# Edges ordered by quarter of their destination, and edge pairs sharing a step with half a node unit

## The diff under test

The edges are put in slots by quarter of the destination (12,500 nodes each) and relation: eight classes. The four quarters are ordered by their number of edges, and all 50,000 edges are placed ahead of the edge stage, with another scheme (windows of two tiles a class; columns, turn, pieces). There are still 200 pairs, 50 for each quarter, and now 100 node units, 25 a quarter. One program of steps takes the place of the two stages: the steps up to 53 hold one edge pair each, the later ones one pair and half a node unit as long as there are both (units begin at step 58, pairs end at 199), and then units alone. A unit's `agg` rows are loaded when 50 + 2n pairs have been scattered. Equal destinations are added within two tiles instead of four. In the shared steps each of the pair's PSUM results has one bank instead of two, the gate products have two banks instead of three, and the square root and reciprocal are done for four pairs at a time.

```diff
-BLOCKS = 4
 ROWS = 125
-COLS = EDGES // BLOCKS // ROWS
-QUAD = 4
-SAME_BLOCKS = QUAD * (QUAD + 1) // 2
-BATCH = 4
+COLS = EDGES // ROWS
+GROUP = 100
+COL_GROUPS = COLS // GROUP
+QUARTERS = 4
+QROWS = NODES // QUARTERS
+CLASSES = NUM_REL * QUARTERS
+PAIRS = -(-(EDGES + QUARTERS * (PAIR - 1)) // (2 * PAIR)) * 2
+SAME_BLOCKS = 3
+WINDOWS = 2 * CLASSES
+WV = PARTS * WINDOWS
+BATCH = 10
-UNITS = -(-NODES // UNIT)
+QUARTER_UNITS = -(-QROWS // UNIT)
+UNITS = QUARTERS * QUARTER_UNITS
+QUARTER_PAIRS = PAIRS // QUARTERS
+NB = QUARTER_PAIRS + 4
+N0 = NB + 4
...
+    def both(self):
+        return self.about >= NB
+    def bank(self):
+        return 0 if self.both else self.odd
+    def unit(self):
+        return At(self.j, self.u // 2 - N0 // 2, self.unroll // 2, self.near // 2)
...
-        B_T, B_P, B_H, B_M, B_G = (bank[0], bank[1], bank[2:4], bank[4:6], bank[6:8])
-        N_X1, N_C, N_X2, N_Y = (bank[1], bank[2:5], bank[5], bank[6:8])
+        B_T, B_H, B_M, B_G = (bank[0:2], bank[2:4], bank[4:6], bank[6:8])
+        N_C, N_X, N_Y = (bank[1:4:2], bank[5], bank[7])
+        RUN = dict(loops=((16, 40), (72, 184), (216, 248)), unroll=8)
+        LAST = N0 + 2 * UNITS + 10
...
# SyncE
-            sp.wait_ge(scattered, 32 * PAIRS)
+                if not at.odd:
+                    k = at.unit + 2
+                    if k.within(UNITS):
+                        row = first_row(mybir.EngineType.SP, k)
+                        sp.wait_ge(scattered, 32 * min(QUARTER_PAIRS + 2 * k.n, PAIRS) if isinstance(k.n, int)
+                                   else 32 * PAIRS if at.about >= PAIRS else (QUARTER_PAIRS + 2 * k.n) * 32)
...
+                        sp.dma_start(agg_in[0:UR, k.slot(2), :, :],
+                                     unit_view(agg, row)).then_inc(agg_loaded[k.slot(2)], 16)
...
# ScalarE
+            def both_step(at):
+                k, half = at.unit, at.odd
+                high_s(at)
+                gate(k, 3 * half)
+                gate(k, 3 * half + 1)
+                if not half:
+                    high_rows(k + 1)
+                normalise(at + 1)
+                high_h(at - 1)
+                gate(k, 3 * half + 2)
+                tanh_cell(k, half)
+                counts(at - 3)
+                high_m(at - 2)
+                summed_copy(at - 4)
+                if half:
+                    relu_2(k - 1)
+                else:
+                    relu_1(k - 1)
+                if at.about % 4 == NB % 4:
+                    roots(at + 2, 4)
...
# VectorE, ahead of the edge stage, for each i of COL_GROUPS and n of 40 batches
+            def lanes(n):
+                wait_from(dve, cols_done, n - HOT_SLOTS + 1)
+                nc.vector.tensor_tensor(hot_lane[:, n % HOT_SLOTS, :, :], iota_lane[:, :, :],
+                                        lane16[:, n * BATCH:(n + 1) * BATCH].unsqueeze(1).to_broadcast([ROWS, P, BATCH]),
+                                        ALU.is_equal).then_inc(lane_ready, 1)
...
# VectorE, shared step
+            def both_step(at):
+                k, half = at.unit, at.odd
+                leads = at.leads()
+                await_statistics(leads[0])
+                low_m(at - 3)
+                result(k - 2 if half else k - 3, 1 - half)
+                low_s(at)
+                if half:
+                    split_1(k - 1)
+                else:
+                    split_2(k - 2)
+                cell_of(k, half)
+                equal(at - 2)
+                if not half:
+                    low_rows(k + 1)
+                low_h(at - 1)
+                hidden(k, half)
+                marked(at - 3)
+                hidden_hi(k, half)
+                equal_before(at - 2)
+                hidden_lo(k, half)
+                rows_to(at - 3)
+                for e in leads:
+                    spread_of(e)
+                    statistics(e + 1)
+                if at.about % 4 == NB % 4:
+                    inverse(at + 2, 4)
+                    shifts(at + 2, 4)
...
# TensorE
+            def columns(n):
+                for c in range(BATCH):
+                    last = nc.tensor.matmul(E_COLS[n % 3][:, c * WV:(c + 1) * WV], hot_lane[:, n % HOT_SLOTS, :, c],
+                                            win_parts[:, i % 2, :, :, b * BATCH + c].rearrange("p n w -> p (n w)"),
+                                            start=True, stop=True)
...
+            def sums(k):
+                pe.wait_ge(m_ready, k.n + 1)
+                pe.wait_ge(same_ready, k.n + 1)
+                wait_from(pe, summed_ready, k.n if k.both else k.n - 1)
+                for to in range(2):
...
+            def both_step(at):
+                k, half = at.unit, at.odd
+                rel_of = relations(at)
+                turn_s(at)
+                chunk(k, 3 * half)
+                chunk(k, 3 * half + 1)
+                layer_h(at - 1, rel_of.get(1))
+                chunk(k, 3 * half + 2)
+                layer_m(at - 2, rel_of.get(2))
+                if half:
+                    mlp2(k - 1)
+                else:
+                    mlp1(k - 1)
+                mlp3(k - 2, half)
+                sums(at - 3)
```

More of the change, by code:

```diff
@@ L56 @@
 assert max(NODES.bit_length() - SRC_LOW, SRC_LOW + DST_HIGH, DST_LOW) <= 11
-BATCH = 4
-BATCHES = COLS // BATCH
+WINDOWS = 2 * CLASSES
+WV = PARTS * WINDOWS
+BATCH = 10
+BATCHES = GROUP // BATCH
 HOT_SLOTS = 4
-PLACE_FROM = [None, 8, 56, 104]
-DECODE_AT = [None, 32, 80, 128]
-assert all(DECODE_AT[b] - PLACE_FROM[b] == BATCHES - 1 for b in range(1, BLOCKS))
+HW = WINDOWS // 2
+TURNS = WV // 4
+AXIS_X = mybir.AxisListType.X
+assert BATCH * WV <= 512
+SPAN = (GROUP * ROWS + 2 * P - 2) // P + 1
+assert TILES - 1 + SPAN <= 512
+APART = 32768.0
 SPARE = 65536.0
 FAR = 1.0e6
-AGG_ROWS = (-(-(NODES + QUAD * P) // P) + 1) * P
+AGG_ROWS = (-(-(NODES + 4 * P) // P) + 1) * P
 AGG_PART = AGG_ROWS // P * D
@@ L106, in n, with about @@
         return self.j * self.unroll + self.u
+    @property
+    def about(self):
+        return self.near + self.u
     def slot(self, ring):
@@ L119, in odd, with leads, ahead @@
         return self.u % 2
+    @property
+    def both(self):
+        return self.about >= NB
+    @property
+    def bank(self):
+        return 0 if self.both else self.odd
+    @property
+    def unit(self):
+        return At(self.j, self.u // 2 - N0 // 2, self.unroll // 2, self.near // 2)
     def is_(self, n):
         return isinstance(self.j, int) and self.n == n
[L125 to L136, removed]
-    def within(self, count):
-        return not isinstance(self.j, int) or 0 <= self.n < count
+    def within(self, count):
+        return 0 <= self.about < count
+    def leads(self):
+        def ahead(n):
+            return 2 + min(4, max(0, n - (NB - 4)))
+        more = ahead(self.about) - ahead(self.about - 1)
+        return [self + (ahead(self.about) - d) for d in range(more, -1, -1)]
 def wait_from(eng, sem, value):
@@ L281, in build @@
         brel_hi = tmp("brel_hi", [2, NUM_REL * D], F16)
+        edge_i = tmp("edge_i", [GROUP, 3, COL_GROUPS, ROWS], I32)
+        edge_f = tmp("edge_f", [GROUP, 3, COL_GROUPS, ROWS])
+        half_up = tmp("half_up", [P, P], F16)
+        fold = tmp("fold", [ROWS, ROWS], F16)
+        ident16 = tmp("ident16", [P, P], F16)
+        half16 = tmp("half16", [P, 1], F16)
+        behind = tmp("behind", [GROUP, COL_GROUPS, COLS], F16)
+        over = tmp("over", [ROWS, COLS])
+        cls16 = tmp("cls16", [ROWS, COLS], F16)
@@ L542, in _ @@
-            run_steps(sp, -3, last=UNITS + 4, step=node_step, **NODE_RUN)
-            for s in range(Y_SLOTS):
-                sp.wait_ge(stored[s], 16 * len(range(s, UNITS, Y_SLOTS)))
+                    sp.wait_ge(unit_row_ready, 1)
+                if k.within(PAIRS):
+                    wait_from(sp, same_ready, k.n - 1)
+                    sp.dma_start(dst_ring[:, k.slot(2), :],
+                                 dst_rows[bass.ds(k.n * 2, 2), :].rearrange("t p -> (t p)").partition_broadcast(P)
+                                 ).then_inc(dst_loaded[k.slot(2)], 16)
@@ L546, in _ @@
+            run_steps(sp, -10, last=LAST, step=step, **RUN)
+            for b in range(Y_SLOTS):
+                sp.wait_ge(stored[b], 16 * len(range(b, UNITS, Y_SLOTS)))
         @block.gpsimd
@@ L594, in _ @@
-            run_steps(pool, -8, last=PAIRS + 5, step=step, **EDGE_RUN)
-            def node_step(at):
-                k = at - 2
-                if k.within(UNITS):
+                            out_offset=bass.IndirectOffsetOnAxis(ap=scatter_idx[:, k.slot(8), t:t + 1], axis=0),
+                            in_=summed[:, k.slot(4), t, :], in_offset=None, compute_op=ALU.add).then_inc(scattered, 16)
+                k = at + 8
+                if k.within(PAIRS):
+                    pool.wait_ge(src_loaded[k.slot(8)], 16 * (k.turn(8) + 1))
+                    wait_from(pool, normed, k.n - 7)
+                    pool.sem_inc(gathers_cleared, 1)
```

(168 more changed lines are left out.)

1077 lines of the change are left out of this document (537 added, 540 removed).

## The program it belongs to

```python
h = jnp.maximum(_layernorm(x, axis=-1), 0.0)
S = h[src]
for r in range(2):                               # two layers with the same weights, by relation
    e = relu(relu(S @ W_rel[r].T + b_rel[r]) @ W_rel[r].T + b_rel[r])
    msgs = jnp.where((rel == r)[:, None], e, msgs)
agg = jax.ops.segment_sum(msgs, dst, num_segments=n_nodes)
i, f, g, o = jnp.split(agg @ W_ih.T + b_ih + b_hh, 4, axis=-1)
c = sigmoid(i) * tanh(g)
hn = sigmoid(o) * tanh(c)
out = x + relu(relu(hn @ W1.T + b1) @ W2.T + b2) @ W3.T + b3
```

## Where the time went without the edit

| what | before |
|---|---|
| median of 3 runs | 2688.08 us |
| the profiled execution, its own time | 2666.92 us |
| its span in the profile | 2665.2 us |
| mean granted TensorE clock | 0.929 of full |
| PE busy | 2270.7 us (85%) |
| PEld (weight loads, beside PE) busy | 1487.8 us (56%) |
| DVE busy | 1859.3 us (70%) |
| ACT busy | 1661.4 us (62%) |
| POOL busy | 1117.9 us (42%) |
| DMA | 392.62 MB, mean 147 GB/s |

### One profiled run, no edit

How to read it: one execution, slowest core, us unless ns; L and a number is a source line. 1 busy time by engine, 2 the same in 40 slices (tenths; PEclk the granted TensorE clock), 3 DMA queues, 4 the chain that set the end, 5 groups by cost and what they waited for, 6 DMA issues and landing times. The chain is left out here.

```text
span 2665.2 us, 50650 instructions
## 1 busy us (share of the span) xinstructions
PE 2270.7 (85%) x14435; PEld 1487.8 (56%) x14436; DVE 1859.3 (70%) x4659; ACT 1661.4 (62%) x3695; POOL 1117.9 (42%) x909
## 2 busy tenths in 40 slices
PE   5487787788877888777778859999999999999997
PEld 2365566666666666666666725555555555555553
DVE  7465665677665666555656638888888888888886
ACT  5365666677656766655666746666666666666663
POOL 0448776777776767677777610000000000000000
PEclk9798998899988998888888979999999999999998
DMA  9975555555554545555555548888888888888776
GB/s 360 373 217 99 90 99 92 93 90 93 96 94 89 90 85 85 95 96 95 95 90 94 80 104 183 190 191 191 190 190 191 190 191 194 188 190 192 189 191 148
DMA packets 382328, 392.62 MB, mean 147 GB/s; under 512 B 259334, under 2 KB 312854, under 8 KB 376088
## 3 DMA queue, kind: packets, MB, share of 16 engines
q0 software_dynamic: 90912, 156.30, 34.6%
q1 hardware_dynamic: 288803, 234.97, 31.3%
q10 hardware_dynamic: 2516, 0.14, 0.1%
HBM read 183.79 MB, written 155.92 MB: 127 GB/s over the span
## 5 line engine op out<-in xcount | busy, mean ns | idle before, releaser
L589 POOL DMA_INDIRECT agg<-summed,scatter_idx x400 | 636.2, 1590 | 279.2 <-issue 159.1
L1170 PE MATMUL bank<-a_hi,ihT 128*128 128x512 f16 x2352 | 701.4, 380 | 28.3 <-DMA a_lo<-row_lo 28.3
L600 POOL DMA_DIRECT2D y<-in_x x98 | 84.0, 857 | 1022.9 <-DVE y L975 980.3
L571 POOL DMA_INDIRECT xg<-in_x,src_ring x400 | 396.3, 991 | 235.3 <-issue 121.2
L1170 PE MATMUL bank<-a_lo,ihT 128*128 128x512 f16 x1176 | 446.7, 380 | 0.0
L1170 PEld LDWEIGHTS bank<-a_hi,ihT 128*128 128x128 f16 x2352 | 230.5, 98 | 307.1 <-issue 30.8
L1089 PE MATMUL bank<-ident,xn 128*128 128x128 f32 x800 | 147.0, 314 | 233.4 <-ACT xn L676 187.5
L879 DVE SCALAR_TENSOR_TENSOR s_lo<-bank,s_hi 128x512 f16<-128x512 f32 x200 | 136.1, 681 | 295.4 <-ACT s_hi L652 263.4
L1105 PE MATMUL bank<-s_hi,relT 128*128 128x256 f16 x1600 | 338.4, 309 | 0.0
L1121 PE MATMUL bank<-relT,h_hi 128*128 x1600 | 333.2, 281 | 1.5 <-issue 1.3
L1089 PEld LDWEIGHTS bank<-ident,xn 128*128 128x128 f32 x800 | 101.9, 158 | 291.1 <-ACT xn L676 180.0
(11 more groups left out here) (138 smaller groups left out, 4949.4 us busy)
## 6 DMA issues: line engine op xcount, KB each, us to landing
agg<-zeros SPq DMA_DIRECT2D x24, 2112.0 KB
agg_in<-agg SPq DMA_DIRECT2D x98, 512.0 KB, 4.6
y<-in_x POOLq DMA_DIRECT2D x98, 512.0 KB, 8.1
out<-y SPq DMA_DIRECT2D x98, 512.0 KB, 7.9
dst_ring<-dst_rows SPq DMA_DIRECT2D x100, 256.0 KB
xg<-in_x,src_ring POOLq DMA_INDIRECT x400
agg<-summed,scatter_idx POOLq DMA_INDIRECT x400
src_ring<-src_slot SPq DMA_DIRECT2D x200, 1.0 KB
```

The costliest lines, as they stand in the source:

```text
L571: nc.gpsimd.indirect_dma_start(out=xg[:, k.slot(8), t, :], out_offset=None, in_=x[:, :], in_offset=bass.IndirectOffsetOnAxis(ap=src_ring[: ...
L589: nc.gpsimd.indirect_dma_start(out=agg[:, :], out_offset=bass.IndirectOffsetOnAxis(ap=scatter_idx[:, e.slot(8), t % 2:t % 2 + 1], axis=0), ...
L1170: last = nc.tensor.matmul(N_C[c % 3][:, :], lhs, rhs, start=i == 0, stop=i == len(todo) - 1)
```

## Forecast, written ahead of the run

It took PE to bound the shared steps, with DVE close, and a chain to bound pairs alone; 165 + 356 + 25 + 1590 + 319 + 25 = 2480 us, predicted as 2490 us, range 2370 to 2640.

## On the chip

Run time went down by 6.8%.

| | before | after |
|---|---|---|
| median | 2688.82 us (4 runs, 2668.82 to 2690.89) | 2503.85 us (4 runs, 2490.38 to 2506.99) |
| ratio to before, 95% interval | | 0.9321 [0.9273, 0.937] |
| span in the profile | 2665.2 us | 2499.5 us |
| PE / DVE / ACT / POOL busy | 85 / 70 / 62 / 42% | 86 / 72 / 65 / 47% |
| mean granted TensorE clock | 0.929 | 0.944 |

What follows compares the result with a forecast made beforehand.

Steps and rivals of the forecast that it cites:

- first pair starts: Placing all columns ahead: 40 DVE lane batches of some 1.0 us plus about 30 us; first pair at 165 us.
- 54 steps with a pair alone: Edge pairs before units begin: 6.6 us each, the pace read late in the old edge stage; 356 us.
- four steps up to the first unit, the seam: The four steps between the pairs alone and the shared steps: 25 us.
- 142 shared steps: One pair and half a unit per step: 11.2 us each against 6.6 + 5.5 = 12.1 apart; 1590 us.
- 29 units alone, and the end: Node units remaining after the shared steps: 11.0 us each, 319 us, plus 25 us at the end.
- late handovers: In shared steps: DVE close behind PE, one bank per pair result, chains that stay; 11.2 us taken over PE's 10.0.
- PE becomes the limit: Shared step: PE has 4.5 + 5.5 = 10.0 us, above DVE 8.8, DMA 8.0 and ACT 7.9.
- nothing is full, the pair waits on a chain: Old edge stage: a pair takes 6.6 us, PE busy 5.5, DVE about 4.3, ACT 4.4; engine-to-engine chain sets pace.
- The steps before the first unit: 54 pairs at 6.6 us (356 us) plus 25 us for the four steps between.
- The zeroing of `agg`: During placing: the zeroing, which kept DMA at 0.93 before, fits under placing at no added time.
- The way to the other side: Shared steps: late handovers idle PE, clock 0.88, 13 us a step, 2740 us; slower by over 1% had chance 0.12.

## Review

### Why the prediction was right, and where its steps missed

**The main cause.** Edge pairs alone left PE a third idle (busy 516 of 800 us with the stages apart), node units alone left POOL idle and PE full; put into one step they take less than one after the other. With the units held back until all pairs had gone, and all else of the change kept, the kernel took 2668.7 us, 0.995 of the kernel before; with shared steps 2503.9 us. The sharing is worth 165 us, and the rest of the change next to nothing: its parts cancel (first pair 67 us later, edge stage 95 us shorter, node stage 34 us longer). Placing has left the steps of the edge stage and sums run over two tiles; either can have made it shorter, and the two were not parted.

**The ledger.** The prediction was 2490 us (2370 to 2640), measured 2504 us.

| term | predicted, us | measured, us |
|---|---|---|
| first pair starts | 165 | 151 |
| 54 steps with a pair alone | 6.6 each, 356 | 6.65 each, 359 |
| four steps up to the first unit, the seam | 25 | 53 |
| 142 shared steps | 11.2 each, 1590 | 11.05 each, 1569 |
| 29 units alone, and the end | 319 + 25 = 344 | 367 |

The measured terms are the dates of the first pair (151.1), of pair 54 (510.4) and of the first unit (563.8), and 142 steps at the measured 11.05 us; the last is what remains to 2499.5. The total came within 14 us partly by luck: placing and the shared steps were put 35 us too high, the way to the first unit and the units alone 55 us too low.

**The shared step (right in size, its cause only half).** The prediction put 10.0 us of PE work in it and 1.2 us for late handovers. PE was busy 10.0 us (272.4 us in 300 us, 27.2 steps) at a clock of 0.99, and idle 1.0 us, most of it once a step ahead of the transposes, with no wait that the profile shows. The pair's part had been read as 5.5 us busy from a stretch that runs on past the last pair; up to the last pair it is 5.2 us a pair at 0.89, and the estimate of 4.5 us at full clock stood close to the 4.4 us measured with the stages apart. DMA, put at 8.0 us, took 9.1 us of a step (a share of 0.82), more than DVE (8.5) and ACT (8.0). PE is not the only limit. With the loads of the relation into PE's registers taken away the step fell by 0.2 us only; with 1.28 us of matmuls left out it fell by 0.47 us, to 10.6 us. Something else, a chain over several engines or DMA, stands right behind PE. "PE becomes the limit" was right for this kernel and would have misled whoever made PE faster next.

**An edge pair alone: "nothing is full, the pair waits on a chain" (it held; the chain was not named).** The prediction read busy times of PE, DVE and ACT and passed over POOL and the scatters. With the stages apart and placing ahead, the chain is that of the scatters: the kernel lets a pair's scatters start only when the pair before has landed. The second scatter starts 1.9 us behind the first, it lands 3.8 to 4.3 us later, and 0.8 us after that the next pair's first scatter starts: 6.8 us a pair. The traces show this in each of the 117 pairs between 600 and 1400 us, and the steps with a pair alone in the kernel after have the same wait (21 times in the 22 pairs of 250 to 400 us); no run took the wait away. POOL stands close behind with 5.2 us busy and its gaps between instructions: 0.97 us more of POOL work a pair made it the limit and the pair 7.1 us long instead of 6.7. In the kernel before, 182 us of added POOL work cost 3 us over the edge stage, so there POOL had room, and only in the last 54 pairs did the addition show (6.6 to 7.0 us a pair). In the shared step the same addition cost 0.08 us: 11 us are long enough for POOL's work and for the landing, which is one reason why sharing pays. The Trainium skill (DMA: Bandwidth & Descriptors, section "SWDGE vs HWDGE vs iDMA") says that DMAs issued from GpSimd have their descriptors computed in software on that engine; the trace agrees so far that these issues occupy POOL, a scatter of 128 rows for 1.59 us and a gather for 1.00 to 1.12 us.

**The steps before the first unit (381 predicted, 413 measured).** The pace was right: pair 54 began at 510.4 us, 6.65 us a pair. The seam was not: it was priced at 25 us for four steps and took 53 us to the first unit's gates. In it ACT stood 10.7 us with no wait that the profile shows, and PE twice about 8 us for DVE, which for its part waited up to 6.3 us for gathered rows. Why these came late was not separated.

**The units alone (319 predicted for 29).** In the steady part a half unit takes 5.5 to 5.8 us as forecast (1800 to 2100 us of the kernel before: 11.0 us a unit). The seven steps right after the last pair took 8.8 us each (first ACT `g_i` at 2117.5 and the eighth at 2179.3): the list of waits shows SyncE held for 21 us in three waits by the scatters of the last pairs, which the last quarter's units need, and that is the likely cause. The slow steps are about 23 us that the sum did not have.

**Placing (165 predicted, 151 measured).** DVE's 40 lane batches took 0.83 us each where 1.0 us was estimated, and PE was the limit: it was busy 31 to 34 us of each 40 at a granted clock of 0.50, the lower of its two levels, and both others waited for it (ACT 64 us in 40 waits, DVE 30 us in 18). The zeroing of `agg`, at a DMA share of 1.0, hid beside it as forecast.

**The way to the other side** (handovers late, clock at 0.88, 13 us a step) did not come: the clock of the shared steps was 0.99 and single PSUM banks cost no wait that the list shows above 0.2 us a step.

### What to carry to other kernels

Two stages limited by different engines are worth interleaving when the sum of each engine's work in the joint step stays below the sum of the two stage times; price it by engine, count POOL's issue gaps with its busy time, and look for waits that the program itself puts between one transfer and the next: a scatter that must land before the next starts fits under a long step and sets the pace of a short one. Then hold the overlap back with all else kept: that one run says whether the gain is the overlap or its by-products. And before paying for a faster limiting engine, take work away from it and see how much of it comes back; here it was about a third.

### What the runs showed of the hardware that was not expected

- While placing, PE issued 7 to 9 small matmuls a microsecond (294 to 347 in 40 us, 48 to 128 columns wide) and was busy 78 to 84% of the time, yet the granted clock stayed at 0.50 (1.2 GHz) for at least 80 us. In the shared steps, with PE 91% busy, it was 0.99. The Trainium skill (TensorE: Matmul & The Clock Gate, section "What's actually happening") states that the gate has two levels, the lower for an idle PE and the full one for a busy PE. The two levels agree; the placing stretch, busy and at the lower level, does not.
- With the stages apart the clock in the edge stage was 0.99 with PE busy 4.4 us of 6.8; with the POOL memset added, which leaves PE's work the same, it was 0.90 and PE was busy 5.0 us of 7.2 (552 us in 800 us). A pace slower by 0.4 us went with a clock lower by a tenth.
- With the stages apart the last of a pair's two scatters (128 rows of 1 KB each, added into DRAM) had landed 3.8 to 4.3 us after it started on POOL, of which POOL was busy 1.6 us.
- ACT's change of tables took 1.28 us (20 each way in 900 us of shared steps), and the square root that follows one began 0.02 us after it ended (1010.64 + 1.28, then 1011.94 us).
- From the landing that POOL waited for to the start of its next scatter 0.8 us passed, in 117 of 117 pairs. A memset of 0.97 us put between the two ran in that time: the scatter started 0.17 us behind the memset's end.
